# A fused attention and mixture-of-experts layer: the feed-forward half summed in PSUM, with routing weights applied before the down-projection

## The chip, the core and the metric

The kernel runs on one core of a Trainium2 chip. The metric is the device time of one execution in microseconds (us), from the first to the last instruction of the slowest core; here there is only one core. The engines are called as in the profile: PE is TensorE's matmul, PEld its weight load, DVE is VectorE, ACT is ScalarE, POOL is GpSimd, and SP issues the transfers.

## The reference, cut to what matters

```python
# x: 8 batches x 512 tokens x 256
h = layernorm(x) * (1 + ca) + sa
x = x + ga * attention(h)                      # 16 heads of 128, causal
h = layernorm(x) * (1 + cb) + sb
gate = h @ Wg + bg                             # 8 logits per token
vals, ids = top_k(gate, 6);  probs = softmax over the kept six
w = probs[:, :6] * (expert kept)               # six routed experts
g, u = h @ Wgate[n] + bgate[n], h @ Wup[n] + bup[n]       # 256 -> 128 each
routed = sum over n of w[:, n] * ((silu(g) * u) @ Wdown[n] + bdown[n])
shared = silu(h @ Ws_up + bs_up) @ Ws_down + bs_down      # 256 -> 256 -> 256
x = x + gb * (routed + shared)
```

## The kernel before, in words

The program has two blocks, one after the other with a barrier between them: `attention_layer`, which writes its result x1 to DRAM, and `feed_forward_layer`, which reads it. Only the second one is concerned here. It walks the 8 batches (B) in order. A batch has 512 tokens (SEQ), which stand as 4 tiles (NT) of 128 tokens; its 256 features are 2 chunks (DC) of 128. There are two shared hidden blocks (NS) and six routed experts (NE).

Products keep fp32 precision by splitting each operand into a rounded high part and the low rest and multiplying in three passes (`split_product`: hi with hi, hi with lo, lo with hi). ACT writes the high part, and DVE or POOL subtracts it for the low part. An up-product (gate or up projection of one expert, or a shared block) is 6 passes of 512 columns; a down-product of one expert is 12 passes of 256 columns, three for each token tile. The logits, the bias product and the transposes run in plain fp32.

Each engine has its own instruction stream, and it waits in that stream for semaphores of the others; nothing is reordered at run time, so the order written in the code is the order of the work. For each expert n PE makes gate and up products, ACT takes the silu of the gate product (`f_gated`), DVE multiplies by the up product (`glu`, writes `f_hid`), ACT writes the high part (`f_hid_hi`), DVE the low part (`lo`), and PE makes the down-product of the expert one step later. DVE then adds that product, multiplied by the token's routing weight, to a sum in SBUF (`add_expert`, L1078 to L1084, `f_sum`). The routing weight of a token is a per-partition scalar there, since the product has tokens on its partitions.

The routing stands at the head of a batch: logits on PE (L1174), transposes to tokens (L1181), `ranks` and `weights` on DVE, and a transpose of the weights (L1197), which the bias product (L1168) needs. The layer norm of the next batch is done on DVE during experts 1 to 3, its transposes (L1137) on PE after expert 4. POOL makes the low parts of the shared blocks and of the next batch's input (`f_shid_lo`, `ht_lo`), and `finish`: the sum times a gate, plus the residual.

Of the kernel before, what the change touches and what calls it, by code (L numbers as in the profile page):

```python
# [745 lines left out]
def feed_forward_layer(nc, shared, small, x1, down_d, out):  # L746

    psum, stage, mod_t, gates, ident, xin, ht32, ht, xres, y, up_loaded, small_loaded, attention_y_free = shared
    wg, bg, b_gate, b_up, b_sup, b_out = small
# [9 lines left out]
    UP, HID, DOWN = NS + 2 * NE, NS + NE, NE + 1  # L762
    ROUTE = 9
    Y_BANK = (4, 6)
    LOGIT_T_BANK, LOGIT_BANK, WEIGHT_T_BANK = 2, 3, 6

    with ExitStack() as ctx:
# [9 lines left out]

        up = pair_of("f_up", [P, UPS, DC, P])
        down_raw = sb("f_down_raw", [P, NE + NS, D])
        down = pair_of("f_down", [P, NE + NS, D])  # L780
        minus_half = sb("f_minus_half", [P, NT])
# [5 lines left out]
        logit_t = sb("f_logit_t", [NG, SEQ])  # L787
# [10 lines left out]
        weight1 = sb("f_weight1", [P, NT, NE + 1])  # L798
        weight_t = sb("f_weight_t", [NE + 1, SEQ])

        gated = sb("f_gated", [P, 2, SEQ])
        hid32 = sb("f_hid32", [P, 2, SEQ])
        hid = [pair_of(f"f_hid{n}", [P, SEQ]) for n in range(2)]
        shid32 = sb("f_shid32", [P, NS, SEQ])
        shid = [pair_of(f"f_shid{n}", [P, SEQ]) for n in range(NS)]
        f = sb("f_sum", [P, NT, D])
# [3 lines left out]
        xres_loaded = sem("f_xres_loaded")  # L810
        y_free = sem("f_y_free")
# [4 lines left out]
        down_split = sem("f_down_split")  # L816
        ln_chain = sem("f_ln_chain")
# [9 lines left out]
        logit_psum = sem("f_logit_psum")  # L827
        route = sem("f_route")
# [3 lines left out]
        weight_t_psum = sem("f_weight_t_psum")  # L832
        weight_t_ready = sem("f_weight_t_ready")
        up_psum = sem("f_up_psum")
        silu_done = sem("f_silu_done")
        glu_done = sem("f_glu_done")
# [4 lines left out]
        summed = sem("f_summed")  # L841
        f_read = sem("f_f_read")
        y_ready = sem("f_y_ready")
        last_gated = sem("f_last_gated")
# [9 lines left out]
        def y_bank(k):  # L854

            return psum[:, Y_BANK[k]:Y_BANK[k] + 2, :].rearrange("p k (t n) -> p (k t) n", t=2)

# [3 lines left out]
        def _(sp):  # L861
# [6 lines left out]
            sp.sem_inc(y_free, DMA_INC)  # L868
            with sp.Fori(0, B - 2) as b:
                sp.dma_start(xres[:], rows(x1, b)).then_inc(xres_loaded, DMA_INC)  # L870
                sp.wait_ge(ln_psum, b * DC + DC)
                sp.dma_start(xin[:], rows(x1, b + 2)).then_inc(x_loaded, DMA_INC)
                sp.wait_ge(y_ready, b + 1)
                sp.dma_start(rows(out, b), y[:]).then_inc(y_free, DMA_INC)
# [58 lines left out]
        def _(act):  # L933
# [21 lines left out]
            def hi(b, n, dst, src):  # L955
                act.activation(dst[0][:], src, ACT.Copy).then_inc(hid_hi, 1)
# [357 lines left out]
```

## Time and profile before

| what | value |
|---|---|
| time, median of 3 runs | 1782.93 us (1780.31 to 1783.55) |
| span of the profiled execution | 1780.9 us |
| attention block and barrier | 0 to 1442.7 us |
| feed-forward block, 8 batches | 1442.7 to 1780.9 us |
| PE busy, share of the span | 96% |
| DVE, ACT, POOL busy | 68%, 53%, 32% |

The profile is one execution; its span is what the program itself takes, and the lowest of the three timed runs lies 0.6 us under it, the median 2.0 us over it. Busy shares are means over two unlike blocks. A busy PE is one that has a matmul in its pipeline: one pass of 512 columns shows 0.39 us, while the next starts 0.23 us after it.

### The profile page before, as it was taken

How to read it: one execution, taken by the hardware profiler on the slowest of the kernel's cores; microseconds unless marked ns; L12 is line 12 of the kernel's file. 1: busy time of each engine (PE TensorE's matmuls, PEld its weight loads, DVE VectorE, ACT ScalarE, POOL GpSimd, SP SyncE). 2: the span in 40 equal slices, each digit the busy share in tenths (PEclk: the TensorE clock that was granted, in tenths of full speed). 3: DMA queues.
4: the chain of work that ended last, by engine and by line, in shares of the span. 5: the costliest groups of instructions: out<-in, count | busy, mean ns of one | idle time of the engine just before them, and what ended most of it. 6: DMA issues, size and time to landing. Idle time of an engine off the chain costs nothing. (4 is left out here: it accounts for less than half of the span.)

```text
span 1780.9 us, 34423 instructions
## 1 busy us (share of the span) xinstructions
PE 1705.5 (96%) x10744; PEld 1528.4 (86%) x10744; DVE 1213.9 (68%) x2992; ACT 952.5 (53%) x2177; POOL 561.8 (32%) x729
## 2 busy tenths in 40 slices
PE   6899999999999999999999999999999979999997
PEld 5899889989998999899989998999899957777776
DVE  5666766676667666766676667666766677777676
ACT  5555555556555555555555555555555554444333
POOL 3332432242233233333233233233333222222221
PEclk9899999999999999999999999999999999999999
DMA  7100010000000000100010001000000011111101
GB/s 266 54 0 0 2 34 0 0 23 12 0 0 27 8 0 0 35 0 0 0 35 0 0 0 35 0 0 0 25 0 0 0 60 36 35 47 35 35 24 36
DMA packets 28685, 38.50 MB, mean 22 GB/s; under 512 B 1783, under 2 KB 26366, under 8 KB 28414
## 3 DMA queue, kind: packets, MB, share of 16 engines
q1 hardware_dynamic: 28670, 38.31, 6.6%
q8 instruction: 8, 0.13, 0.0%
q14 instruction: 7, 0.06, 0.0%
HBM read 29.92 MB, written 8.39 MB: 22 GB/s over the span
## 5 line engine op out<-in xcount | busy, mean ns | idle before, releaser
L302 POOL TENSOR_SCALAR probs<-probs,inv_sum 128x256 f32<-128x256 f32 (+2 forms) x384 | 179.0, 483 | 705.9 <-DVE inv_sum L533 705.9
L380 ACT ACTIVATE probs<-probs,neg_max 128x256 f32<-128x256 f32 (+3 forms) x512 | 283.1, 554 | 154.4 <-DVE neg_max L526 154.4
L559 DVE TENSOR_TENSOR pt_lo<-psum,pt_hi 128x512 fp32r<-128x512 f32 (+1 forms) x384 | 207.4, 596 | 94.1 <-ACT pt_hi L396 90.0
L396 ACT ACTIVATE pt_hi<-psum 128x512 fp32r<-128x512 f32 (+1 forms) x384 | 174.4, 527 | 137.6 <-PE psum L701 137.6
L526 DVE CUSTOM_DVE_ANT_0 probs<-psum,mask 128x256 f32<-128x256 f32 (+3 forms) x512 | 220.6, 486 | 12.3 <-PE psum L584 12.2
L584 PE MATMUL psum<-ht_hi,ws_hi 128*128 128x512 f32 x512 | 202.4, 395 | 1.9 <-POOL ht_lo L196 1.9
L584 PE MATMUL psum<-ht_lo,ws_hi 128*128 128x512 f32 x512 | 201.6, 394 | 0.0
L584 PE MATMUL psum<-ht_hi,ws_lo 128*128 128x512 f32 x512 | 200.8, 392 | 0.0
L555 DVE TENSOR_TENSOR v_lo<-psum,v_hi 128x512 fp32r<-128x512 f32 x128 | 87.8, 690 | 160.8 <-ACT v_hi L389 160.8
L701 PE MATMUL psum<-ident,probs 128*128 128x128 f32 x1280 | 164.3, 275 | 24.8 <-DVE v_lo L555 24.8
L584 PE MATMUL psum<-kt_hi,qt_hi 128*128 128x256 f32 (+3 forms) x512 | 178.9, 349 | 1.4 <-DVE kt_lo L466 1.4
L389 ACT ACTIVATE v_hi<-psum 128x512 fp32r<-128x512 f32 x128 | 76.6, 599 | 192.3 <-PE psum L584 192.3
L288 POOL TENSOR_TENSOR ws_lo<-wqk,ws_hi 128x512 fp32r<-128x512 f32 x129 | 167.1, 1296 | 19.6 <-POOL ws_hi L286 18.0
L584 PE MATMUL psum<-kt_lo,qt_hi 128*128 128x256 f32 (+3 forms) x512 | 168.7, 329 | 0.0
L584 PE MATMUL psum<-kt_hi,qt_lo 128*128 128x256 f32 (+3 forms) x512 | 167.6, 327 | 0.0
L701 PEld LDWEIGHTS psum<-ident,probs 128*128 128x128 f32 x1280 | 144.5, 141 | 26.4 <-DVE v_lo L555 26.4
L584 PE MATMUL psum<-pt_lo,v_hi 128*128 128x512 f32 (+3 forms) x512 | 165.0, 322 | 0.0
L584 PE MATMUL psum<-pt_hi,v_hi 128*128 128x512 f32 (+3 forms) x512 | 163.6, 320 | 1.1 <-DVE pt_lo L559 1.1
L584 PE MATMUL psum<-pt_hi,v_lo 128*128 128x512 f32 (+3 forms) x512 | 164.5, 321 | 0.0
L584 PE MATMUL psum<-wo_hi,z_hi 128*128 (+1 forms) x512 | 143.4, 280 | 2.0 <-DVE z_lo L508 2.0
L466 DVE SCALAR_TENSOR_TENSOR kt_lo<-psum,kt_hi 128x512 fp32r<-128x512 f32 x128 | 88.5, 692 | 81.1 <-ACT kt_hi L351 81.0
L584 PE MATMUL psum<-wv_hi,ht_lo 128*128 (+1 forms) x512 | 143.8, 281 | 0.0
(159 smaller groups left out, 4367.0 us busy)
## 6 DMA issues: line engine op xcount, KB each, us to landing
xin<-in_x SPq DMA_DIRECT2D x8, 512.0 KB, 3.5
xres<-in_x SPq DMA_DIRECT2D x8, 512.0 KB, 4.5
x_dram<-y SPq DMA_DIRECT2D x8, 512.0 KB, 3.2
xin<-x_dram SPq DMA_DIRECT2D x8, 512.0 KB, 3.8
xres<-x_dram SPq DMA_DIRECT2D x8, 512.0 KB, 4.2
wqk<-in_wqk SPq DMA_DIRECT2D x1, 3584.0 KB, 18.2
block_out<-y SPq DMA_DIRECT2D x7, 512.0 KB, 3.2
stage<-in_wv SPq DMA_DIRECT2D x4, 512.0 KB, 10.8
```

The lines of the kernel that those rows point to most:

```text
L288: pool.tensor_tensor(ws[1][:], src, ws[0][:], ALU.subtract).then_inc(w_staged, 1)
L302: pool.tensor_scalar(row, row, inv_sum[:, odd, t:t + 1], 1.0, ALU.mult, ALU.mult).then_inc(p_norm, 1)
L380: act.activation(row, row, ACT.Exp, bias=neg_max[:, odd, t:t + 1], scale=-1.0, accum_out=row_sum[:, odd, t:t + 1]).then_inc(p_exp, 1)
L389: act.activation(v[0][:, 2 * half:2 * half + 2, :].rearrange("p t n -> p (t n)"), psum[:, V_BANK[half], :], ACT.Copy).then_inc(v_hi, 1)
L396: act.activation(pt[0][:, n * 4 * P:n * 4 * P + T_WIDTH[n]], psum[:, T_BANK[odd][n], 0:T_WIDTH[n]], ACT.Copy).then_inc(t_hi, 1)
L466: dve.scalar_tensor_tensor(out=dst[1][:], in0=psum[:, QK_BANK[1 - odd][n], :], scalar=(-SCALE, 1.0)[n], in1=dst[0][:], op0=ALU.mult, op1=A ...
L526: dve.tensor_tensor_reduce(out=probs[:, odd, tile_at(t):tile_at(t + 1)], in0=psum[:, S_BANK[odd][t], S_COL[t]:S_COL[t] + width], in1=mask[ ...
L555: dve.tensor_tensor(out, psum[:, V_BANK[half], :], hi, ALU.subtract).then_inc(v_split, 1)
L559: dve.tensor_tensor(pt[1][:, at], psum[:, T_BANK[odd][n], 0:T_WIDTH[n]], pt[0][:, at], ALU.subtract).then_inc(t_split, 1)
L584: last = pe.matmul(out, stationary(s), moving(m), start=start and n == 0, stop=stop and n == len(PASSES) - 1, skip_group_check=skip)
L701: last = pe.transpose(psum[:, T_BANK[odd][n], col + (t - j) * P:col + (t - j + 1) * P], probs[:, odd, tile_at(t) + j * P:tile_at(t) + (j + ...
```

## The change

The attention block stays. In the feed-forward block, all eight batches are written out instead of looped, and:

- The routing weight is applied to the hidden activations (hidden units on partitions, tokens along the row) and no longer to the down-product. For that the weight of each expert must stand on all 128 partitions. The weights are split, transposed to rows (`weight_transposes`) and copied by ACT (`route_rows`); for each expert a product with a selection matrix `pick` spreads its row over 128 partitions in PSUM bank 7, and ACT copies that to `f_wb` (`spread`, on PE and on ACT). There is one PSUM bank for it, so a product waits for the copy of the one before.
- POOL multiplies the silu by that weight (`weigh`) before DVE's `glu`.
- All down-products, the shared one and the bias product (now in the rounded type) add up in two PSUM banks (`f`); `add_expert`, `add_shared` and `f_sum` are gone. DVE reads the finished sum (`gate_output`), and the next batch's shared down-product waits for that read (`f_read`).
- The logits use the split operands in 4 passes and are made one batch ahead: `logits_read`, `ranks` and `weights` of batch b+1 stand inside batch b. The input of the next batch has a second buffer, and its layer norm stands two batches ahead.
- The shared blocks' low parts move from POOL to DVE; POOL keeps the input's low part and the residual. The down-products of experts 4 and 5 move into the next batch.

```diff
         @block.gpsimd
...
+            def weigh(b, n):
+                pool.wait_ge(wb_ready, b * NE + n + 1)
+                pool.wait_ge(silu_done, b * HID + NS + n + 1)
+                pool.tensor_tensor(gated[:, n % LAG, :], gated[:, n % LAG, :], wb[b % 2][:, n, :], ALU.mult)\
+                    .then_inc(weighted, 1)
+
+            def add_residual(b):
+                pool.wait_ge(f_read, b + 1)
                 pool.wait_ge(xres_loaded, b * DMA_INC + DMA_INC)
...
+            for b in range(B):
+                if b + 1 < B:
+                    ht_split_lo(b + 1)
+                for n in range(NE):
+                    weigh(b, n)
+                    if n == 0 and b >= 1:
+                        add_residual(b - 1)
...
         @block.scalar
...
+            def route_rows(b):
+                act.wait_ge(w_rows_psum, b + 1)
...
+                act.activation(w_stack[:], psum[0:STACK, MISC[0], :], ACT.Copy).then_inc(w_rows_ready, 1)
+
+            def spread(b, n):
+                act.wait_ge(wb_psum, b * NE + n + 1)
...
+                act.activation(wb[b % 2][:, n, :], psum[:, MISC[1], :], ACT.Copy).then_inc(wb_ready, 1)
...
+            for b in range(B):
+                for m in range(NS):
+                    shared(b, m)
...
+                if b + 1 < B:
+                    ht_evacuate(b + 1)
+                for n in range(NE):
+                    if b or n >= 2:
+                        silu(b, n)
+                    if n == (2 if b else 3) and b + 1 < B:
+                        route_exp(b + 1)
+                    if n >= 4 and b >= 1 and b + 1 < B:
+                        spread(b + 1, 3 * n - 11)
+                    hi(b, n)
+                    if n == (3 if b else 5) and b + 1 < B:
+                        route_rows(b + 1)
+                    if n >= 4 and b >= 1 and b + 1 < B:
+                        spread(b + 1, 3 * n - 10)
+                    if n in (3, 4) and b >= 1 and b + 1 < B:
+                        spread(b + 1, 3 * n - 9)
+                if b == 0:
+                    for n in range(NE):
+                        spread(1, n)
...
         @block.vector
...
+            for b in range(B):
+                for m in range(NS):
+                    shared_lo(b, m)
+                glu(b, 0)
+                lo(b, 0)
+                if b >= 1:
+                    gate_output(b - 1)
+                glu(b, 1)
+                lo(b, 1)
+                if b + 1 < B:
+                    logits_read(b + 1)
+                    ranks(b + 1)
+                glu(b, 2)
+                lo(b, 2)
+                if b + 1 < B:
+                    weights(b + 1)
...
         @block.tensor
...
+            for b in range(B):
+                shared_up(b, 0)
...
+                shared_up(b, 1)
+                if b >= 1:
+                    if b + 1 < B:
+                        layer_norm_transposes(b + 1)
+                    down_product(b - 1, NE - 2)
+                expert_up(b, 0)
+                if b >= 1:
+                    down_product(b - 1, NE - 1)
+                expert_up(b, 1)
+                if b == 0:
+                    weight_transposes(0)
+                    for n in range(NE):
+                        spread(0, n)
+                    layer_norm_transposes(1)
+                if b >= 1 and b + 1 < B:
+                    logits(b + 1)
+                shared_down(b)
+                if b >= 1 and b + 1 < B:
+                    logit_transposes(b + 1)
+                down_product(b, 0)
+                for n in range(2, NE):
+                    expert_up(b, n)
...
```

On POOL, one batch of the loop before, from the second low part of the shared blocks to the residual (L915 and L918 are `finish` of the same batch):

```order
L908 TENSOR_TENSOR f_shid_lo<-f_shid,f_shid_hi 128x512 [waits f_hid_hi]
...
L899 TENSOR_TENSOR f_rstd<-f_mv,f_minus_half 128x4 [waits f_ln_var]
L903 TENSOR_TENSOR ht_lo<-ht,ht_hi 128x1024 [waits f_ht_hi]
...
L58 ISA [waits f_summed]
L915 ISA [waits f_y_free]
L915 TENSOR_TENSOR y<-f_sum,gates 128x1024
L58 REGISTER_ALU [waits f_xres_loaded]
L918 TENSOR_TENSOR y<-y,xres 128x1024 [waits f_f_read]
```

And one batch now (L910 is the low part of the next batch's input, L915 `weigh`, L921 `add_residual` of the batch before):

```order
L910 TENSOR_TENSOR ht_lo<-ht,ht_hi 128x1024 [waits f_ht_hi]
L915 TENSOR_TENSOR f_gated<-f_gated,f_wb 128x512 [waits f_silu_done,f_wb_ready]
L921 TENSOR_TENSOR y<-y,xres 128x1024 [waits f_xres_loaded,f_f_read]
L915 TENSOR_TENSOR f_gated<-f_gated,f_wb 128x512 [waits f_silu_done,f_wb_ready] x3
L906 TENSOR_TENSOR f_rstd<-f_mv,f_minus_half 128x4 [waits f_ln_var]
L915 TENSOR_TENSOR f_gated<-f_gated,f_wb 128x512 [waits f_silu_done,f_wb_ready] x2
```

The low part of the next batch's input stood behind the layer norm's rstd, during the experts, and stands ahead of the first `weigh` now; the residual of the batch before stands between the first and the second `weigh`.

On DVE before, experts 0 and 1 of a batch (L1067 is `glu`, L1024 `lo`, L1080 `add_expert` of expert 0; the ranks stand ahead of the first row):

```order
L1067 SCALAR_TENSOR_TENSOR f_hid<-psum,b_up,f_gated 128x512 [waits f_silu_done]
...
L1060 TENSOR_TENSOR f_weight<-f_kept,f_inv_total 128x4x6 [waits f_weight_ready]
L1024 TENSOR_TENSOR f_hid_lo<-f_hid,f_hid_hi 128x512 [waits f_hid_hi]
...
L1066 REGISTER_ALU [waits f_up_psum]
L1067 SCALAR_TENSOR_TENSOR f_hid<-psum,b_up,f_gated 128x512 [waits f_silu_done]
...
L993 BN_STATS f_stats<-xin 128x6 [waits f_x_loaded]
...
L1024 TENSOR_TENSOR f_hid_lo<-f_hid,f_hid_hi 128x512 [waits f_hid_hi]
...
L1074 REGISTER_ALU [waits f_f_read,f_summed]
L1080 TENSOR_SCALAR f_sum<-psum,f_weight 128x256 [waits f_down_psum,f_weight_ready]
```

And in a batch now, from the shared blocks' low parts (L1105) to the first rows of the next batch's ranks (L1110 is `glu`, L1115 `lo`, L1125 `gate_output` of the batch before, L1054 `logits_read`):

```order
L1105 TENSOR_TENSOR f_shid_lo<-f_shid,f_shid_hi 128x512 [waits f_hid_hi] x2
L1110 SCALAR_TENSOR_TENSOR f_hid<-psum,b_up,f_gated 128x512 [waits f_weighted,f_up_psum]
L1115 TENSOR_TENSOR f_hid_lo<-f_hid,f_hid_hi 128x512 [waits f_hid_hi]
L1125 TENSOR_TENSOR y<-psum,gates 128x512 [waits f_y_free,f_down_psum]
...
L1110 SCALAR_TENSOR_TENSOR f_hid<-psum,b_up,f_gated 128x512 [waits f_weighted,f_up_psum]
L1115 TENSOR_TENSOR f_hid_lo<-f_hid,f_hid_hi 128x512 [waits f_hid_hi]
L1054 TENSOR_SCALAR f_logit_t<-psum,bg 16x512 [waits f_logit_t_psum]
L1058 COPY f_logit<-psum 128x64 [waits f_logit_psum]
```

The logits of the next batch are read behind the low part of expert 1, and each `glu` waits for POOL (`f_weighted`) where it waited for ACT (`f_silu_done`). On PE the transposes of these logits wait for that read, and the code above has them between the shared down-product and expert 0's down-product.

## Rows read from the trace of the kernel before

**Rows 1.** Stretches: length, busy PE, PEld, DVE, ACT, POOL (counts), clock, DMA share, GB/s.
```profile
1442.70:1490.40 47.70, 43.45 (x220) 31.64 (x220) 36.49 (x71) 24.03 (x30) 12.86 (x11) 0.96 0.21 67
1490.40:1736.60 246.20, 235.43 (x1251) 186.49 (x1252) 183.90 (x402) 103.82 (x144) 65.74 (x37) 0.97 0.12 36
1736.60:1780.90 44.30, 35.32 (x190) 29.13 (x188) 29.86 (x57) 13.76 (x20) 6.06 (x4) 0.92 0.12 36
```

**Rows 2.** Chain that ended last, 1530 to 1781: start, length, engine, line.
```profile
1532.28 7.09 PE psum L1129 x30
...
1541.73 15.77 PE psum L1129 x84
1557.50 0.87 PE psum L1137 x8
...
1566.29 0.62 PE psum L1168 x2
...
1570.06 1.81 PE psum L1174 x4
...
1573.46 0.34 PE psum L1181 x4
...
1583.25 14.20 PE psum L1129 x84
...
1777.65 0.69 DVE y L1123
```

**Rows 3.** The same view of two single batches.
```profile
1528.40:1570.00 41.60, 39.83 (x211) 31.57 (x210) 30.71 (x67) 17.52 (x24) 10.99 (x6) 0.96 0.12 38
1570.00:1610.00 40.00, 38.23 (x210) 30.20 (x210) 30.46 (x67) 17.47 (x24) 10.99 (x6) 1.00 0.13 39
```

**Rows 4.** Groups by line, 1440 to 1781: busy, mean ns, idle before them.
```profile
L1067 DVE SCALAR_TENSOR_TENSOR f_hid<-psum,b_up,f_gated 128x512 f32<-128x512 f32 x48 | 35.9, 748 | 26.0 <-PE psum L1129 15.5 <-ACT f_gated L967 10.5
L1024 DVE TENSOR_TENSOR f_hid_lo<-f_hid,f_hid_hi 128x512 fp32r<-128x512 f32 x48 | 33.1, 689 | 14.7 <-ACT f_hid_hi L956 14.7
L967 ACT ACTIVATE f_gated<-psum,b_gate 128x512 f32<-128x512 f32 x48 | 33.0, 689 | 28.2 <-PE psum L1129 27.9
...
L908 POOL TENSOR_TENSOR f_shid_lo<-f_shid,f_shid_hi 128x512 fp32r<-128x512 f32 x16 | 22.1, 1401 | 0.0
...
L1089 DVE TENSOR_TENSOR f_sum<-psum,f_sum 128x512 f32<-128x512 f32 x16 | 10.3, 686 | 28.8 <-PE psum L1168 28.8
...
L967 ACT ACT_TABLE_LOAD x8 | 10.3, 1283 | 0.1
L938 ACT ACTIVATE ht<-psum,mod_t 128x512 f32<-128x512 f32 x14 | 10.1, 775 | 2.8 <-PE psum L1137 2.8
...
L1029 DVE TENSOR_SCALAR f_logit_t<-psum,bg 8x512 f32<-8x512 f32 x8 | 5.9, 738 | 0.6
```

**Rows 5.** Groups by shape, ACT and POOL, 100 to 1400 (attention block).
```profile
L422 ACT ACTIVATE z_hi<-psum 128x512 fp32r<-128x512 f32 x119 | 70.8, 595 | 7.1 <-PE psum L584 7.1
...
L288 POOL TENSOR_TENSOR ws_lo<-wqk,ws_hi 128x512 fp32r<-128x512 f32 x120 | 154.8, 1290 | 18.2 <-POOL ws_hi L286 17.1
```

**Rows 6.** DVE, ACT and POOL in order of time, 1561 to 1564: start, length.
```profile
1561.25 0.75 DVE L1067 SCALAR_TENSOR_TENSOR f_hid<-psum,b_up,f_gated 128x512 f32<-128x512 f32 x1 [1.33 <-PE psum L1129]
...
1562.03 0.63 ACT L956 ACTIVATE f_hid_hi<-f_hid 128x512 fp32r<-128x512 f32 x1 [1.56 <-DVE f_hid L1067]
1562.57 1.04 ACT L944 ACTIVATE ht_hi<-ht 128x1024 fp32r<-128x1024 f32 x1
...
1563.69 2.38 POOL L903 TENSOR_TENSOR ht_lo<-ht,ht_hi 128x1024 fp32r<-128x1024 f32 x1 [13.48 <-ACT ht_hi L944]
```

**Rows 7.** POOL and DVE in order of time, 1533 to 1539.
```profile
1533.17 2.42 POOL L918 TENSOR_TENSOR y<-y,xres 128x1024 f32<-128x1024 f32 x1
...
1533.23 2.64 DVE L1036 TENSOR_TENSOR f_equal<-f_logit 128x256 f32<-128x256 f32 x1
1538.75 0.43 DVE L1045 TENSOR_TENSOR f_above<-f_above,f_equal 128x256 f32<-128x256 f32 x1
```

More of the change, by code:

```diff
@@ L746, in feed_forward_layer @@
 def feed_forward_layer(nc, shared, small, x1, down_d, out):
[L751 to L752 removed]
+    psum, stage, mod_t, gates, ident, xin, ht32, ht_first, xres, y, up_loaded, small_loaded, attention_y_free = shared
+    wg, bg, b_gate, b_up, b_sup, b_raw = small
     B, SEQ, D = x1.shape
@@ L984, in _, with ht_evacuate @@
-            with act.Fori(0, B - 1) as b:
-                batch(b)
-            batch(B - 1, last=True)
+            act.wait_ge(small_loaded, len(small) * DMA_INC)
+            def ht_evacuate(b):
+                if b >= 2:
+                    act.wait_ge(ht_split, b - 1)
+                for c in range(DC):
+                    act.wait_ge(ln_psum, (b - 1) * DC + c + 1)
+                    act.activation(ht32[:, c, :], psum[:, MISC[c], :], ACT.Identity,
+                                   bias=mod_t[:, 2 * DC + c, b:b + 1],
+                                   scale=mod_t[:, 3 * DC + c, b:b + 1]).then_inc(ht32_ready, 1)
+                act.wait_ge(ht32_ready, (b - 1) * DC + DC)
+                if b >= 2:
+                    act.wait_ge(up_psum, (b - 1) * UP)
+                act.activation(ht[b % 2][0][:], ht32[:], ACT.Copy).then_inc(ht_hi, 1)
@@ new lines, in gate_output @@
+            def gate_output(b):
+                dve.wait_ge(down_psum, b * DOWN + DOWN)
+                if b >= 1:
+                    dve.wait_ge(y_free, b * DMA_INC)
+                for k in range(2):
+                    at = slice(k * NT // 2, (k + 1) * NT // 2)
+                    gate = gates[:, b:b + 1, D:2 * D].to_broadcast([P, NT // 2, D])
+                    last = dve.tensor_tensor(y[:, at, :], f[:, at, :], gate, ALU.mult)
+                last.then_inc(f_read, 1)
+            dve.wait_ge(consts, 4)
@@ L1139, in layer_norm_transposes, with logits @@
                     last.then_inc(ln_psum, 1)
-            def up_product(k, bank):
-                if k == 0 or k in UP_ENDS:
+            def logits(b):
+                if b >= 1:
+                    pe.wait_ge(ht_split, b)
+                for c in range(DC):
+                    for m in range(2):
+                        last = pe.matmul(psum[:, MISC[0], :], wg2[:, c, :], ht[b % 2][m][:, c, :],
+                                         start=c == 0 and m == 0, stop=c == DC - 1 and m == 1)
+                last.then_inc(logit_t_psum, 1)
@@ new lines, in shared_down @@
+            def shared_down(b):
+                pe.wait_ge(shid_split, b * NS + NS)
+                pe.wait_ge(w_rows_ready, b + 1)
+                if b == 0:
+                    pe.wait_ge(down_split, 2)
+                else:
+                    pe.wait_ge(f_read, b)
+                for t in range(NT):
+                    for m in range(NS):
+                        split_product(f[:, t, :], lambda s: shid[m][s][:, t * P:(t + 1) * P],
+                                      lambda k: down[k][:, NE + m, :], t % 2 == 0 and m == 0, False, skip=True)
+                    last = pe.matmul(f[:, t, :], w_stack[:, t * P:(t + 1) * P], b_stack[:], start=False, stop=False,
+                                     skip_group_check=True)
+                last.then_inc(down_psum, 1)
```

455 lines of the change are left out of this document (229 added, 226 removed).

## The prediction, made blind

> **What bounds the kernel now.** I read the stretches first, then the chain of work that ended last, then the groups of the feed-forward block, and last DVE, ACT and POOL in order of time. The attention block is the same in both kernels, so only the 338.2 us from 1442.7 on count. Counted from the first shared silu of one batch to that of the next, they are 47.7 us up to batch 1, 246.2 us for six batches (41.0 each) and 44.3 us for the last [rows 1]. In the middle stretch PE is busy for 235.4 of 246.2 us and the others far less: PE sets the pace. The chain says the same: it runs through PE passes, 30 up passes in 7.09 us (0.236 each) and 36 up and 48 down passes in 14.20 us, which leaves (14.20 - 36 x 0.236) / 48 = 0.119 for a down pass [rows 2]. The same 84 passes also occur with 15.77 us; that batch has a mean granted clock of 0.96 and takes 41.6 us, the other 1.00 and 40.0 us [rows 2, 3]. So one stretch at the half level, 1.2 of 2.4 GHz, costs 1.6 us here.
>
> **What the change takes from PE.** Per batch: 14 up-products of 6 passes (84 x 0.236 = 19.8), 96 down passes (11.4), 4 rounded bias passes (0.5, where the plain fp32 ones take 0.62 each), 4 logit passes of 512 columns (0.9 where 1.81 stands now), the transposes (0.34 for the logits, 0.87 for the layer norm, and an estimate of 0.5 for the weights) and 6 spreading passes (1.4). That is 35.7 us where 41.0 pass now [rows 1, 2]. If PE still set the pace, a batch would gain 5.3 us.
>
> **What it puts in a row instead.** In the new order I find one closed chain through ACT, POOL, DVE and PE. ACT takes silu(n+1) only after hi(n), hi(n) waits for glu(n), glu(n) for weigh(n), and weigh(n) for silu(n). One such link of silu, weigh, glu and hi is 0.69 + 1.40 + 0.75 + 0.63, and the hand-overs seen are 0.03 from DVE to ACT and 0.08 from ACT to POOL [rows 4, 6]; with 0.2 for the four of them a link takes 3.65. The trace has no such product on POOL; the same shape and operand count took 1.40 in `f_shid_lo` and 1.29 in the attention block [rows 4, 5]. I take 1.40, the nearer one, and 1.29 as the lower bound. Spreading copies have no row either; a PSUM copy of this shape took 0.60 [rows 5]. The chain of one batch, from the end of hi(5) of the batch before:
>
> - ACT: last spreading copy 0.60, two shared silus and two shared high parts 2.64, two layer-norm evacuations 1.55 less 0.1 of overlap, ht_hi 1.04, hand-overs 0.15 [rows 4 to 6]: 5.9.
> - POOL: ht_lo, now ahead of every weigh, 2.38 + 0.08: 8.35.
> - Expert 0: weigh, glu, hi, lo with 0.69 for lo: 3.65, so 12.0.
> - DVE: gate_output of the batch before, two pieces of 0.69 with some overlap, 1.2. POOL: add_residual 2.42 + 0.08 [rows 7], ahead of weigh(1): 15.7.
> - Expert 1 with lo: 19.35.
> - DVE: logits_read, 0.74 in its old form, less 0.1 of overlap; PE: transposes 0.34 and a hand-over of 0.1: 20.45.
> - PE: expert 0's down-product 1.4 and the gate product of expert 2, 6 passes and a drain of 0.2, 1.6: 23.45.
> - Expert 2: 27.1. The table load for silu after the exp 1.28, expert 3: 32.05.
> - ACT: route_rows 0.6; PE: first spreading pass and gate product of expert 4, 1.9; the link of expert 4: 38.2.
> - ACT: a spreading copy 0.6; PE: spread and gate product of expert 5, 1.9; its link: 44.35.
>
> The ranks are not in this sum: DVE has them done about 4 us after the transposes, before weigh(2) ends. That holds if the 2.64 us of `f_equal` are not its own length: the trace shows it during a 2.42 us add on POOL, while another DVE op over 256 elements took 0.43 [rows 7]. In the new order POOL is idle during the ranks. The Trainium skill, SBUF — State Buffer, section "Who interferes with whom", says that a DVE instruction with two SBUF inputs and a GpSimd instruction that reads SBUF exclude each other for the whole instruction; the trace agrees with the 2.64 beside 0.43. That rule speaks against a change that gives POOL six more products per batch. If `f_equal` and its like were long by themselves, the ranks would end 3.6 us later and add up to 2 us to a batch, 12 us in all.
>
> PE has 35.7 us of work in 44.35, so it stands still for 8.6: at the shared down-product for `f_read` (it arrives about 10.95, the read ends 13.2), at the logit transposes (from 16.5 to 19.95, with expert 0's ready down-product queued behind them), and about 1 us each at the weights' transposes, the first and the fourth spread. With 1.8 us of idle in a batch PE now falls to the half level in some batches, for the 1.6 us above [rows 3]. The 3.0 us of PE work behind the logit transposes lie on the chain, so this costs between 0 and 3.0; a stretch costs 1.6 where all of it is on the path, and part of it can fall on passes that have time, so I take 1.0. A batch: 45.3. The transfers cost nothing: the next input is loaded behind the layer-norm transposes, some 30 us ahead of its statistics, and the DMA engines are 12% busy [rows 1].
>
> **The first batch** has the routing of two batches in a row. From 1442.7: the selection matrix, the small splits and the zeroes are some 13 short DVE ops, 3.8 in all, so the logits come at 1446.5; with PE at the half level, the logits, the first shared product, its transposes, the ranks (DVE also splits the up-weights against POOL's down-weights) and the weights are ready at about 1460.4. Weight rows 1461.8. Then six spreads one by one, pass, drain and copy 1.17 to 1.37 each: 1469.5. Layer-norm transposes, evacuation, ht_hi and ht_lo: 1475.8. Experts 0 and 1 to lo(1): 1481.6. Down-product, gate and up product, logits, transposes: 1488.1; ranks 1492; expert 2 and silu 3, exp and weights of batch 1: 1497.6; experts 3 to 5: 1507.6; six spreads one by one again: 1515.8; the first shared product and its silu: 1517.7. So 75 us where 47.7 pass now [rows 1], 70 to 80 with the clock.
>
> **The last batch** has no routing, layer norm or ht: shared part 2.7, silu(0) to lo(0) 4.35, gate_output 1.2, shared down-product 3.4, 3.0 for down and gate product, four links 14.6, lo(5) 0.7, down-product 1.7, and the end: two gates and two adds 2.75, and the transfer 2.55, as the last add at 1777.65 + 0.69 to 1780.9 shows [rows 2]. Sum 37.0 where 44.3 pass now.
>
> **Sum.** 1442.7 + 75 + 6 x 45.3 + 37.0 = 1826.5 us of span, 45.6 more than 1780.9. The median of the runs lies 2.0 above the span, so I predict 1828 us.
>
> **The rivals.** *PE keeps the pace*: the waits for `f_read` and for the logits' read come in time, and a batch takes PE's 35.7. For it: PE is 96% busy now [rows 1] and loses 5 us. Against it: nothing in the order lets gate_output pass lo(0), or the logits' read pass lo(1), and both lie behind POOL's ht_lo. 1442.7 + 75 + 6 x 35.7 + 37 + 2 = 1771. It decides where the chain is under 37.8 us, the break-even of the sum above; I'd have to be wrong by 6.5 us in 44. *Shorter links*: overlaps that I missed take 3 to 7.5 us from a batch, down to the break-even; 1783 to 1810. For it speaks that POOL's spans are rough, against it that nearly every term is a row of its own. *More at the half level*: with a fifth of the batch idle in pieces, PE works at 1.2 GHz over most of what lies on the chain (the gate products of experts 2, 4 and 5, 6.8 us): 6 more per batch, 1442.7 + 80 + 6 x 50 + 38 + 2 = 1863. *The table load* costs more than its 1.28: here it ends and the next activation follows without a gap [rows 4]. The Trainium skill, ScalarE: Activation LUTs, section "What ACT_TABLE_LOAD costs", adds a drain of about 1.4 to it; no drain is to be seen beside the 0.1 us of idle before 8 loads in this trace. It would be 1.4 per batch, an estimate of 1837 by that page.
>
> **How the numbers follow.** The closed chain as above, 1810 to 1849, 0.75, the table load's 1.4 in it at 0.03; shorter links 0.08, with 0.03 of it near the break-even; PE keeps the pace 0.08; more at the half level 0.09. The range 1803 to 1849: below, 1.29 per product (0.7 per batch), no half level (1.0), the first batch 70, the last 36, which gives 1811, and half of the shorter links; above, 3.0 at the half level and 80 for the first batch, 1845, and the 0.6 per batch that the ranks may cost. It holds 0.8; the rest is on either side. About 0.2% (3.6 us) is what a measurement can tell from no change; faster by more has 0.08, within it 0.03, slower 0.89.
>
> **What would show it.** In the changed profile: about 45 us from one first shared silu to the next; PE's waits at the logit transposes for DVE's logits_read, 3 us or more each batch, and at the shared down-product for gate_output; DVE's longest waits for POOL's weigh; PE busy well under 90% in this block and its clock under 0.97; POOL's ht_lo and add_residual on the chain; spreads in a row of six twice, in batch 0 alone. The prediction is wrong if PE has no wait over 2 us in a middle batch, if weigh takes well under 1.2, or if the gate products of experts 2 to 5 start without waiting for ACT.

## The result, and the profile after

Changed kernel: 1833.3 us, median of four runs (1832.8 to 1835.5). Kernel before, beside it: 1783.1 us. Ratio 1.029, 95% interval 1.0275 to 1.0304: the change costs 50 us. Predicted were 1828 us with a range of 1803 to 1849. The time is close, but PE's work, its waits and the last batch were mis-sized, and a mark that was to refute the prediction was met; the section on the prediction takes these up.

The stretches of [rows 1] again, cut at the first shared silu of each batch (columns as there); the first three are the first batch, six middle batches, and the last, the other two are single batches as in [rows 3]:

```profile
1442.70:1516.47 73.77, 52.60 (x211) 38.78 (x212) 35.29 (x97) 33.34 (x45) 18.61 (x18) 0.78 0.14 43
1516.47:1790.06 273.59, 247.35 (x1261) 194.52 (x1261) 109.92 (x287) 114.41 (x174) 81.57 (x53) 0.96 0.11 33
1790.06:1831.80 41.74, 34.44 (x202) 29.41 (x200) 14.26 (x21) 10.56 (x17) 10.03 (x7) 0.97 0.12 38
1561.46:1605.52 44.06, 39.61 (x211) 31.01 (x210) 18.85 (x51) 19.07 (x30) 13.84 (x9) 1.00 0.12 36
1605.52:1652.19 46.67, 42.52 (x211) 33.55 (x210) 18.87 (x51) 19.07 (x30) 13.84 (x9) 0.93 0.11 35
```

Against before, the first batch pays 26.1 us (73.8 for 47.7), the six middle ones 27.4 (45.6 each for 41.0), and the last gives 2.6 back. So half of the loss falls in one batch out of eight, where PE's mean granted clock is 0.78, for 0.96 before. In the middle PE is busy for 90% of the time, not for the 96% of before.

The chain of waits through one middle batch (start, length, engine and name, line; pieces left out lie between):

```profile
1566.69 0.56 POOL f_ht_lo L910
...
1569.07 1.30 POOL f_gated L915
...
1573.90 2.37 POOL y L921
1576.27 1.25 POOL f_gated L915
...
1579.75 0.66 DVE f_logit_t L1054
...
1580.45 0.42 PE psum L1226 x4
1580.87 3.00 PE psum L1200 x18
...
1584.72 1.30 POOL f_gated L915
...
1589.67 1.29 POOL f_gated L915
...
1592.38 0.58 ACT f_w_stack L972
...
1593.00 0.49 PE psum L1240
1593.50 1.60 PE psum L1200 x6
...
1595.94 1.30 POOL f_gated L915
...
1599.39 0.47 PE psum L1240
1599.86 1.60 PE psum L1200 x6
```

The view counts only 0.56 us of ht_lo, which lasts 2.43, and leaves out expert 0's glu, hi, lo and gate_output, which lie between the product at 1569.07 and add_residual at 1573.90. It is the chain of the prediction, piece for piece: ht_lo, the product with the weight, add_residual, the product of expert 1, the logits' read, PE for expert 0's down-product and expert 2's gate product, then expert after expert. Three groups by line (columns as in [rows 4]) give its sizes:

```profile
L915 POOL TENSOR_TENSOR f_gated<-f_gated,f_wb 128x512 f32<-128x512 f32 x48 | 62.0, 1293 | 147.8 <-ACT f_gated L993 147.8
L1110 DVE SCALAR_TENSOR_TENSOR f_hid<-psum,b_up,f_gated 128x512 f32<-128x512 f32 x48 | 36.0, 750 | 158.4 <-POOL f_gated L915 158.4
L921 POOL TENSOR_TENSOR y<-y,xres 128x1024 f32<-128x1024 f32 x7 | 16.6, 2376 | 24.7 <-DVE y L1125 24.7
```

All of DVE's 158.4 us of idle before glu is put down to POOL's product, which takes 1.293 us on the mean, the lower value that the prediction had for it. What did not come as forecast are PE's waits (who waited <- for whom: us in total, times, longest), here over the six middle batches:

```profile
PE psum L1226 <- DVE f_logit_t L1054: 9.6, 6, 1.6
PE psum L1240 <- ACT f_w_stack L972: 7.9, 6, 1.3
PE psum L1200 <- DVE y L1125: 6.0, 6, 1.0
PE psum L1240 <- ACT f_wb L978: 1.6, 6, 0.3
PE psum L1233 <- DVE f_w_cols L1101: 1.1, 4, 0.3
```

Some 4.4 us a batch, where 8.6 were predicted. Either PE has more work than the sum gave it and all but sets the batch itself, or the chain sets it and PE's extra work only fills gaps. The experiments were chosen to tell these two apart, and to find the price of each part.

### The profile page after: what moved, and what is told of

Read it like the earlier page. It is cut to its first block and busy times, and to the rows that moved or that the text cites. A ratio compares the mean times of both kernels' runs of the same rounds, so it can differ in the third digit from the quotient of the medians.

```text
span 1831.8 us, 33908 instructions
## 1 busy us (share of the span) xinstructions
PE 1726.5 (94%) x10760; PEld 1544.4 (84%) x10760; DVE 1122.9 (61%) x2866; ACT 969.4 (53%) x2219; POOL 587.4 (32%) x757
## 5 line engine op out<-in xcount | busy, mean ns | idle before, releaser
L584 PE MATMUL psum<-wv_lo,ht_hi 128*128 (+1 forms) x512 | 143.7, 281 | 0.0
```

Of the source, the lines that this page charges most:

```text
L584: last = pe.matmul(out, stationary(s), moving(m), start=start and n == 0, stop=stop and n == len(PASSES) - 1, skip_group_check=skip)
```

## The experiments

Each kernel was timed beside the kernel before. "First", "middle" and "last" are the stretches above, in the profiled execution.

| kernel | us | ratio to before, 95% | first | middle, each | last |
|---|---|---|---|---|---|
| the change | 1833.3 | 1.029 (1.0275 to 1.0304) | 73.8 | 45.6 | 41.7 |
| two_banks | 1822.8 | 1.0233 (1.0216 to 1.025) | 67.7 | 44.8 | 41.7 |
| logits_early | 1816.2 | 1.0196 (1.0179 to 1.0213) | 73.7 | 42.5 | 41.6 |
| pool_late | 1809.9 | 1.016 (1.0143 to 1.0177) | 75.7 | 41.4 | 41.7 |
| weigh_dve | 1796.7 | 1.0086 (1.0069 to 1.0103) | 70.1 | 40.2 | 40.6 |
| no_spread | 1776.1 | 0.9976 (0.9966 to 0.9985) | 70.5 | 36.7 | 40.5 |
| full_rows | 1782.6 | 1.0005 (0.9995 to 1.0014) | 70.4 | 38.0 | 38.8 |
| full_spread | 1789.7 | 1.0038 (1.0026 to 1.0051) | 73.9 | 38.8 | 40.4 |
| full_rows_pool | 1833.6 | 1.0284 (1.0266 to 1.0302) | 77.7 | 45.3 | 39.2 |
| down_late | 1837.1 | 1.0318 (1.0291 to 1.0344) | 73.7 | 45.6 | 41.7 |
| combined | 1768.2 | 0.9921 (0.9904 to 0.9937) | 60.6 | 37.4 | 38.8 |
| best | 1759.6 | 0.9868 (0.9851 to 0.9885) | 60.5 | 36.0 | 38.9 |
| best2 | 1756.8 | 0.9854 (0.9836 to 0.9872) | 57.8 | 36.0 | 38.9 |

Where the edit doesn't reach it, the first batch still moves by 2 to 4 us from one kernel's profile to the next (73.7 and 75.7, 70.4 and 73.9); so a few us there prove nothing by themselves, while the last five middle batches of a kernel repeat within 0.4 us wherever all five have the full clock.

**two_banks.** Spreads alternate between two PSUM banks.

```diff
...
-                if n >= 1:
-                    pe.wait_ge(wb_ready, b * NE + n)
-                pe.matmul(psum[:, MISC[1], :], pick[:, n, :], w_stack[:], start=True, stop=True).then_inc(wb_psum, 1)
+                if n >= 2:
+                    pe.wait_ge(wb_ready, b * NE + n - 1)
+                pe.matmul(psum[:, MISC[(n + 1) % 2], :], pick[:, n, :], w_stack[:], start=True, stop=True).then_inc(wb_psum, 1)
```

> The six spreading passes in a row go alternately to two PSUM banks, so that a pass no longer waits for the copy of the one before it. If the serial spreads of the first batch are part of its extra 26 us: the spacing falls from 1.24 to 1.54 us to ACT's copy of about 0.62, 3.6 us for the first row of six and 4.5 for the second, and the 0.27 that PE waits at the fourth spread of a middle batch goes six times: 1833.3 - 8.1 - 1.6, about 1823.5. If these rows lie beside other work (the layer norm of batch 1 in the first, the last down-products in the second): within 2 us of 1833.

It came to 1822.8, as the first theory had it. The first batch is 6.1 us shorter, and PE's waits there for the copies of the spread rows fall from 7.8 to 1.7 us: these rows are part of its loss of 26 us, not the most of it. The other 5 us lie in the middle: 0.27 of wait per batch, and less time at the half level.

**logits_early.** DVE reads the transposed logits out of PSUM earlier, ahead of glu(1).

```diff
                     gate_output(b - 1)
+                    if b + 1 < B:
+                        logits_read(b + 1)
                 glu(b, 1)
                 lo(b, 1)
                 if b + 1 < B:
-                    logits_read(b + 1)
+                    if b == 0:
+                        logits_read(b + 1)
                     ranks(b + 1)
```

> DVE reads the transposed logits right behind gate_output, ahead of glu(1) and lo(1). If the closed chain through lo(1) sets the batch: PE's wait of 1.6 us at the logit transposes goes in six batches, and the half level comes a little less often: 1833.3 - 9.6, about 1822 to 1824. If another path of the same length stands behind it (hi(1) for silu(2), the routing rows for the first spread): the 1.6 us appear there as a new wait, and the time stays within 2 us of 1833.

It gave 17.1 us, nearly twice the 9.6 of the waits. A middle batch takes 42.4 with the clock at 1.00 in all of the last five:

```profile
1601.99:1644.37 42.38, 39.45 (x211) 30.97 (x210) 18.78 (x51) 19.07 (x30) 13.79 (x9) 1.00 0.13 38
```

That is 1.65 less than the 44.06 of a batch at full clock, so the wait went and no new one took its place; the rest is the half level. In the changed kernel, in the batch that took 46.67, PE stands still before the logit transposes and then runs the next 5.5 us at 0.50, 1.2 GHz (stretches, columns as in [rows 1]):

```profile
1623.00:1624.20 1.20, 0.00 (x0) 0.00 (x0) 1.11 (x2) 0.05 (x1) 0.00 (x0) 1.00 0.86 283
1624.20:1629.70 5.50, 5.22 (x21) 4.80 (x22) 3.08 (x13) 0.00 (x0) 0.00 (x0) 0.50 0.09 33
```

The 18 passes on the chain behind that wait take 3.00 us in the batch shown first and here

```profile
1625.09 5.43 PE psum L1200 x18
```

which is 2.43 of the 2.61 us between the two batches. The same wait of 1.6 us is there in both; one batch kept the full clock and the other lost it. Without that wait none of the last five lost it.

**pool_late.** POOL takes ht_lo behind weigh(0) and add_residual behind weigh(1).

```diff
-                if b + 1 < B:
+                if b == 0:
                     ht_split_lo(b + 1)
                 for n in range(NE):
                     weigh(b, n)
-                    if n == 0 and b >= 1:
+                    if n == 0 and b >= 1 and b + 1 < B:
+                        ht_split_lo(b + 1)
+                    if n == 1 and b >= 1:
                         add_residual(b - 1)
```

> POOL takes ht_lo behind weigh(0) and add_residual behind weigh(1). If it is these two that hold up the experts: weigh(0) is 1.7 us earlier and weigh(1) 5 us, so both PE's wait for f_read (1.0) and that for the logits' read (1.6) go: 1833.3 - 6 x 2.6, about 1818. If PE's own work (39.5 us busy of 44.0) is what holds up the rest, the same: no more than 1818 less what the clock gives back, not the 5 us per batch of POOL's two operations (1803). If DVE's operations beside POOL's two long ones stretch, as f_above did from 0.42 to 2.44 us beside f_down_lo: about 1830 or more.

1809.9: the first theory, and the clock on top as in logits_early. A middle batch now is

```profile
1601.74:1643.03 41.29, 39.41 (x211) 30.96 (x210) 20.30 (x51) 19.15 (x31) 13.86 (x9) 1.00 0.13 39
```

It falls from 44.06 to 41.3, by little more than the 2.6 of the two waits and not by the 5 that POOL's two operations last: PE has 39.4 us of work in it, and its wait of 1.3 for the weight rows stays.

**weigh_dve.** The product with the weight runs on DVE ahead of glu.

```diff
...
-                pool.tensor_tensor(gated[:, n % LAG, :], gated[:, n % LAG, :], wb[b % 2][:, n, :], ALU.mult)\
-                    .then_inc(weighted, 1)
...
+                dve.tensor_tensor(gated[:, n % LAG, :], gated[:, n % LAG, :], wb[b % 2][:, n, :], ALU.mult)\
+                    .then_inc(weighted, 1)
+
             def glu(b, n):
+                weigh(b, n)
...
```

> The product with the routing weight runs on DVE ahead of glu, not on POOL; POOL keeps ht_lo and add_residual. If the chain through POOL sets the batch: each link is about 0.7 us shorter, lo(1) comes about 5 us earlier, and PE's waits for f_read, the logits' read and the weight rows go (1.0, 1.6, 1.3): about 4 us in six batches and 3 in the first, 1833.3 - 27, about 1806. If PE's own 39.5 us and the granted clock set the batch and the waits are only where the rest shows, it can't be below 1442.7 + 72 + 6 x 39.5 + 41 + 2 = 1795. If POOL's product is hidden: within 3 us of 1833.

1796.7, 9 us better than expected, again with the clock at 1.00:

```profile
1552.97:1593.19 40.22, 39.38 (x211) 31.09 (x210) 25.17 (x57) 19.17 (x29) 6.56 (x3) 1.00 0.13 40
```

Now PE all but sets the pace, 39.4 busy of 40.2, and a middle batch is shorter than the 41.0 of before. On DVE the product takes 0.69 us, but 2.36 in expert 0 of this batch, where it starts beside POOL's ht_lo. What remains over 1783 lies in the first batch. But PE's 39.4 is 3.7 above the 35.7 that the prediction gave its work.

**no_spread.** On top of weigh_dve, without the spreading passes and copies from batch 2 on; those batches use the spread weights of batches 0 and 1 again.

```diff
             def spread(b, n):
...
+                if b >= 2:
+                    pe.sem_inc(wb_psum, 1)
+                    return
                 pe.matmul(psum[:, MISC[1], :], pick[:, n, :], w_stack[:], start=True, stop=True).then_inc(wb_psum, 1)
```

> On top of weigh_dve, batches 2 to 7 leave out the spreading passes and the PSUM copies and use the spread weights of batches 0 and 1 again; transposes and weight rows stay. If six spreading passes cost PE the 1.4 us that the prediction gave them: 1796.7 - 6 x 1.4, about 1788. If each costs 0.62, as the starts of the passes around it in the changed kernel's trace say, and the 0.5 of wait at the first goes too: 1796.7 - 6 x 4.2, about 1772.

1776.1: 20.6 us less, 3.5 a batch, where the prediction's 1.4 for six passes would have made it 8.4 us. PE's busy time falls by 3.65 a batch, so a spread costs it about 0.6, as the starts of passes around it say; PE's wait for the weight rows stays (0.5 before, 0.6 here).

**full_rows.** On top of weigh_dve, zero rows up to 128.

```diff
-        b_stack = sb("f_b_stack", [STACK, D], F32R)
+        b_stack = sb("f_b_stack", [P, D], F32R)
-        pick = sb("f_pick", [STACK, NE, P], F32R)
-        w_stack = sb("f_w_stack", [STACK, SEQ], F32R)
+        pick = sb("f_pick", [P, NE, P], F32R)
+        w_stack = sb("f_w_stack", [P, SEQ], F32R)
...
+            zero = zeros[:].rearrange("p c n -> p (c n)")
...
+            for k in range(SEQ // (DC * P)):
+                dve.tensor_copy(w_stack[:, k * DC * P:(k + 1) * DC * P], zero).then_inc(padded, 1)
```

> On top of weigh_dve, the selection matrix, the weight rows and the bias stack are padded with zero rows from 40 to 128, so that every pass in the stretch works over 128 rows; same sums. If the 0.38 beyond a pass's 0.24 comes from going from 128 rows to 40 and back: 6 x 0.38 for the spreads and some 0.7 for the four bias passes, 3 us in each of six batches, less 1.7 for the padding in the first: 1796.7 - 16, about 1781. If it comes from the pass itself or its place between other products: 1796.7 + 1.7, about 1798.

1782.6, 14.1 us faster with 88 rows of zeros more in every such pass, as the first theory had it. A middle batch has 3.3 us less PE work than the 39.4 of weigh_dve:

```profile
1589.45:1627.26 37.81, 36.01 (x211) 30.79 (x211) 25.16 (x57) 18.94 (x30) 6.57 (x3) 1.00 0.14 42
```

PE in order of time around a spread, in the changed kernel (40 rows):

```profile
1594.68 0.40 PE L1200 MATMUL psum<-ht_hi,f_up_lo 128*128 128x512 f32 x1
1595.01 0.49 PE L1240 MATMUL psum<-f_w_stack,f_pick 40*128 40x512 f32 x1
1595.43 0.50 PE L1200 MATMUL psum<-ht_hi,f_up_hi 128*128 128x512 f32 x1
1595.77 0.39 PE L1200 MATMUL psum<-ht_lo,f_up_hi 128*128 128x512 f32 x1
```

and in full_rows (128 rows):

```profile
1580.03 0.40 PE L1209 MATMUL psum<-ht_hi,f_up_lo 128*128 128x512 f32 x1
1580.27 0.39 PE L1249 MATMUL psum<-f_w_stack,f_pick 128*128 128x512 f32 x1
1580.50 0.40 PE L1209 MATMUL psum<-ht_hi,f_up_hi 128*128 128x512 f32 x1
1580.73 0.39 PE L1209 MATMUL psum<-ht_lo,f_up_hi 128*128 128x512 f32 x1
```

From the last up pass before the spread to the second one behind it, 1.09 us pass in the first and 0.70 in the second: 0.39 is the price of going from 128 rows to 40 and back. The weight loads (PEld) of the changed kernel at that place show where:

```profile
1594.45 0.19 PEld L1200 LDWEIGHTS psum<-ht_hi,f_up_lo 128*128 128x128 f32 x1
1595.01 0.18 PEld L1240 LDWEIGHTS psum<-f_w_stack,f_pick 40*128 40x128 f32 x1 [0.36 <-issue]
1595.43 0.19 PEld L1200 LDWEIGHTS psum<-ht_hi,f_up_hi 128*128 128x128 f32 x1 [0.24 <-issue]
```

A load of the same size as its neighbours lies one pass ahead of its product (1594.45 for 1594.68). The load of the 40 rows, and the first one of 128 rows behind it, start with their own product: they are not taken ahead. (So a weight load can overlap the product that is written ahead of it; the products keep the written order.) The Trainium skill, TensorE: Matmul & The Clock Gate, section "Step-by-step: what each phase is for", says that loads are pulled ahead of running products where the row groups don't conflict or the second weight buffer takes them; which of these fails here, no run shows. The load itself is no longer (0.18 and 0.19). The page's section "Why this matters for your kernels" gives a single product of 32 rows the time of one of 128; in these runs a pass of 40 rows between passes of 128 costs 0.39 more, and the measurement decides.

**full_spread.** The zero rows for the spreads alone; against full_rows the bias product goes back to 40 rows:

```diff
-                    last = pe.matmul(f[:, t, :], w_stack[:, t * P:(t + 1) * P], b_stack[:], start=False, stop=False,
+                    last = pe.matmul(f[:, t, :], w_stack[0:STACK, t * P:(t + 1) * P], b_stack[:], start=False, stop=False,
```

> weigh_dve with zero rows for the spreading passes alone; the four bias passes of a batch stay at 40 rows. If each change between 40 and 128 rows costs alike: most of the 2.4 us per batch of full_rows is the six spreads' and the last batch keeps its 40.6: 1796.7 + 1.5 - 6 x 1.6 to 6 x 2.3, 1784 to 1789. If it is the bias passes, as the last batch of full_rows suggests with 1.8 us less and no spread in it: 1796.7 + 1.5 - 6 x 0.6, 1794 or more.

1789.7, just above the first range, with a first batch 3.8 us longer than in weigh_dve; the middle batch gives the share cleanly. PE's busy time in it is 39.4 in weigh_dve, 37.3 here, 36.1 in full_rows: 2.0 for six spreads and 1.2 for four bias passes, 0.3 each for both kinds. So each change of rows costs about alike, as the first theory had it; a batch gets 1.4 shorter and not 2.0, as PE waits 0.5 more in it.

**full_rows_pool.** The zero rows of full_rows in the changed kernel, the weighing left on POOL. This run decides between chain and PE.

> The changed kernel, weighing on POOL as it was, with the zero rows of full_rows: PE has about 3 us less of work in a batch, 36 of 44. If the closed chain through POOL sets the batch, as predicted: only what PE does on the chain gets shorter, two spreads of 0.4 each and what lies ahead of the shared down-product; waits grow by the rest, and the half level stays or comes oftener: 1833.3 - 6 x 0.8 - 1.8 of the last batch + 1.5 of padding, 1827 to 1831. If PE's own 39.5 us set the batch and its waits are only what is left over: 3 us in each of six batches, 1833.3 - 18 - 1.8 + 1.5, about 1815.

1833.6: nothing gained, and above the range of the first theory, with 3.5 us less PE work per batch at the same clock. Where PE waited 4.4 us a batch, it now waits 7.2, nearly the 8.6 of the prediction:

```profile
PE psum L1235 <- DVE f_logit_t L1056: 18.0, 6, 3.0
PE psum L1209 <- DVE y L1127: 9.5, 6, 1.7
PE psum L1249 <- ACT f_w_stack L974: 8.3, 6, 1.7
PE psum L1249 <- ACT f_wb L980: 6.4, 6, 1.1
```

The batches take 45.0 to 45.4 at 0.96, like this one, and 46.2 at 0.93:

```profile
1610.82:1655.81 44.99, 37.60 (x212) 32.15 (x211) 18.88 (x51) 18.92 (x31) 13.81 (x9) 0.96 0.12 36
```

The closed chain sets the batch: work taken from PE turns into waits. At the same clock a batch is about 0.5 us shorter (45.6 at 0.96 and 46.6 at 0.93 in the changed kernel), but the half level is in every batch, so the mean gains only 0.3, for the 2.3 of the same edit on weigh_dve. The last batch gains 2.5 us, and the first is 3.9 longer, of which the edit explains about 1.5; the rest is within what first batches move by.

**down_late.** POOL's split of the down-weights waits for the ranks of batch 0.

```diff
+            pool.wait_ge(route, 7)
             for k in range(2):
                 pool.wait_ge(down_hi, k + 1)
```

> The changed kernel with one edit: POOL's split of the down-weights, 4.8 us, starts only after the ranks of batch 0. If POOL's product is what stretches DVE's f_logit sum to 1.34 us and f_above to 2.44: they take 0.19 and 0.42, the ranks of batch 0 come 3.2 us earlier and the first batch is 3 us shorter: about 1830. If they are long by themselves: 1833 to 1835. If the split, then ending about 1459 to 1463, stretches DVE's up-weight split and the layer norm of batch 1 in turn: between the two.

1837.1: no gain, so the expected 1830 failed. Two of its four times are 1833.3 (the profiled one) and 1833.6, as in the changed kernel, and two 1840.7 and 1842.1; what adds 8 us to these no profile shows. The first half of the expectation holds. In the changed kernel, two DVE sums of the ranks run beside POOL's split:

```profile
1450.29 4.81 POOL L926 TENSOR_TENSOR f_down_lo<-f_down_raw,f_down_hi 128x1024 fp32r<-128x1024 f32 x2 [6.07 <-ACT f_down_hi L947]
```

```profile
1451.47 1.34 DVE L1061 TENSOR_TENSOR f_logit<-f_logit 128x32 f32<-128x32 f32 x1
1452.95 2.44 DVE L1066 TENSOR_TENSOR f_above<-f_logit 128x256 f32<-128x256 f32 x1
```

and in down_late, with POOL idle then, the same two, and a third that POOL's split now meets:

```profile
1450.82 0.19 DVE L1062 TENSOR_TENSOR f_logit<-f_logit 128x32 f32<-128x32 f32 x1
1451.15 0.42 DVE L1067 TENSOR_TENSOR f_above<-f_logit 128x256 f32<-128x256 f32 x1
1456.61 1.88 DVE L1094 TENSOR_TENSOR f_w_raw<-f_kept,f_inv_total 128x24 f32<-128x24 f32 x1
```

The ranks are done 3.8 us earlier, 3.2 of it by the shorter operations. DVE then waits 2.25 us for the exp, which ACT has queued behind the two shared silus; with the 1.88 the weights are ready at 1459.1 instead of 1458.9. The stall moved to ACT and to another operation beside POOL's split.

**combined.** weigh_dve, two_banks, full_rows and down_late in one kernel; batch 1's spreads go between products instead of in one row, part of PE's side of which is (against the changed kernel):

```diff
-                    if n == (3 if b else 5) and b + 1 < B:
+                    if n == (3 if b else 4) and b + 1 < B:
                         weight_transposes(b + 1)
...
-                    for n in range(NE):
+                    for n in range(1, 4):
                         spread(1, n)
```

> weigh_dve, two_banks, full_rows and down_late together, and in batch 0 the weight rows of batch 1 one expert earlier, with batch 1's spreads between the products of expert 5 and of the shared part instead of in one row. If the terms add: middle batches 40.2 - 3 = 37.2, the first 70 - 7.5 for two banks - 3 for the early rows - 3 for the late split + 1.7 for the padding = 58, the last 40: 1442.7 + 58 + 6 x 37.2 + 40 + 2, about 1766. If padding brings nothing: about 1784, level with the kernel before. If the first batch is held by the layer norm of batch 1 and not by the spreads: 1775 to 1795.

**best.** Without down_late, with logits_early; POOL's split is late here because ACT's part of it is, behind the first silus. In ACT's order (against combined):

```diff
+                    if n == 3 and b >= 1 and b + 1 < B:
+                        route_rows(b + 1)
                     hi(b, n)
-                    if n == (3 if b else 4) and b + 1 < B:
-                        route_rows(b + 1)
+                    if n == 4 and b == 0:
+                        route_rows(1)
```

> combined, with: the logits' read early as in logits_early; in the middle batches the weight rows copied ahead of hi(3), the layer-norm statistics behind lo(3); in the first batch the gate weights and logits ahead of selection matrix, padding and bias stack, the down-weights' split behind the first silus, and the layer norm of batch 1 ahead of the last up-weights' split. If the remaining waits of a middle batch (0.45, 0.5) go: 37.15 to 36.2. If the first batch is held by that prologue: 60.6 to about 55. Both: 1768.2 - 5.7 - 5.6, about 1757. If the first batch is held by something else: about 1762.

**best2.** Three moves more, on DVE and POOL (against best):

```diff
+            layer_norm_statistics(1)
             weights(0)
...
             layer_norm_apply(1)
+            for m in range(NS):
+                shared_lo(0, m)
...
+            layer_norm_rstd(1)
             for k in range(2):
                 pool.wait_ge(down_hi, k + 1)
```

> best with three moves in the first batch: the layer-norm statistics of batch 1 on DVE while it waits for the exp, POOL's rstd ahead of the split of the down-weights, and the low parts of the shared hidden values ahead of the last up-weights' split. The chain of best runs from POOL's split (4.69 us, to 1463.2) through rstd, apply, the last split and the shared low parts to the shared down-product at 1469.1. If these set the first batch: the shared down-product starts at 1465 to 1466, 1759.6 - 3.5, about 1756. If ht_lo of batch 1 or the spreads of batch 0 stand behind them: 1758 to 1760.

The three came to 1768.2, 1759.6 and 1756.8, for about 1766, 1757 and 1756 expected. The middle batch of best2 has a PE without waits to speak of:

```profile
1573.28:1609.01 35.73, 35.38 (x212) 30.80 (x211) 25.20 (x57) 18.95 (x30) 7.23 (x3) 1.00 0.15 45
```

That is the 35.7 a batch that the prediction's rival "PE keeps the pace" had named. As a whole best2 is 26 us (1.5%) faster than the kernel before. In best, the middle came as expected, the first batch did not: it stayed at 60.5. POOL's split of the down-weights (4.69 us, to 1463.2) lay on its chain, and best2's three moves took 2.6 of it.

## Why the prediction came near, and where it was wrong

**The chain, right.** Its steps, in us from the end of hi(5), as predicted and as measured in the batch of 44.06:

| end of | predicted | measured |
|---|---|---|
| ht_hi | 5.9 | 5.5 |
| ht_lo | 8.35 | 8.0 |
| lo(0) | 12.0 | 11.55 |
| add_residual | 15.7 | 15.2 |
| lo(1) | 19.35 | 18.7 |
| logit transposes | 20.45 | 19.8 |
| gate product of expert 2 | 23.45 | 22.8 |
| hi(2) | 27.1 | 26.5 |
| hi(3) | 32.05 | 31.4 |
| hi(4) | 38.2 | 37.7 |
| hi(5) | 44.35 | 44.07 |

That it sets the batch is shown from both sides: shortened (pool_late, weigh_dve) the batch follows, and with PE's work shortened (full_rows_pool) it hardly does.

**The product on POOL, mis-sized by little.** 1.29, not 1.40; the same shape in the attention block [rows 5] was the nearer row.

**PE's work, wrong.** 39.6 busy, not 35.7. The step that failed priced the six spreads like up passes (1.4) and the four bias passes at 0.5, from the length of an ordinary pass. Each of the ten has 40 rows between passes of 128 and costs about 0.3 to 0.4 more. The rest of the step was right: with those passes padded, PE is busy for 35.4 to 35.6 us in a middle batch of best2.

**PE's waits, wrong through that.** 1.6 at the logit transposes for 3.45, 1.0 at the shared down-product for 2.25; "well under 90%" busy is 90%. "The prediction is wrong if PE has no wait over 2 us" was met, with a time within 0.3%: a mark on PE's waits tests PE's work, not the chain. full_rows_pool, with less work on PE, comes nearer to the forecast waits (3.0 and 1.6 on the mean).

**The half level, too small.** 45.6 on the mean less the chain's 44.05 is 1.55 a batch, for the 1.0 taken, inside its bounds 0 to 3.0. The 18 passes behind the logit transposes give 8.0 of the 9.2 us that this makes over six batches.

**The ranks, right.** They take 3.0 us, from 1580.9 to 1583.9, with POOL idle, for the forecast 4; `f_equal` takes 0.42 of it, for 2.64 beside POOL's add [rows 7]. By the Trainium skill, SBUF — State Buffer, section "Who interferes with whom", DVE instructions with two SBUF inputs and POOL's reads exclude each other; down_late agrees, with 0.42 for 2.44.

**The table load, right.** The load in expert 3 starts at 1587.55, 0.02 behind hi(2), and silu(3) at 1588.85: 1.28 and no drain.

**The first batch, right within 1.2, in part by luck.** 73.8 for 75; the spreads end at 1468.7 and 1514.2 for the 1469.5 and 1515.8 forecast. Between them the errors cancel: the weights of batch 1 are ready 3.7 us early (1493.9 for 1497.6), and from there to the end of the second row of spreads 20.4 us pass for 18.2, with a granted clock of 0.64 from 1500 on. Of the 26 us over before, the edits of combined took back 13, those of best2 16; how much of the rest belongs to which cause is not shown.

**The last batch, wrong by 4.7.** 41.7 for 37.0. The sum let the chain run to the end; in truth PE does, from the shared down-product on:

```profile
1799.94 0.94 PE psum L1200 x6
...
1804.83 15.48 PE psum L1200 x90
```

The shared down-product takes 4.9, not 3.4, for its four bias passes (with them padded, the last batch is 39.2, at a clock of 1.00 for 0.97). The 90 passes behind it take 15.5 where 3.0 and three links gave 13.95: an expert is 12 up and 12 down passes, 12 x 0.236 + 12 x 0.119 = 4.26, longer than the link of 3.65. And expert 0's gate product came 1.4 us after ACT was ready for it. The term should have been the larger of link and PE work, not the link.

**The sum.** First batch -1.2, six batches +1.8, last +4.7: 1831.8 of span for 1826.5. The chain, which carries most of the sum, came 0.3 us per batch under the forecast; the half level came 0.55 over it, so these two cancel in part.

**A bound of a rival, wrong.** The prediction let "PE keeps the pace" decide where the chain is under 37.8 us. PE would set the pace only under its own 35.7; between the two the chain still sets a batch that is shorter than before.

What stays open: why the clock falls in some batches and not in others behind the same 1.6 us of wait, and what in the loads' order keeps the load of 40 rows from being taken ahead.

## What to carry to other kernels

When work leaves the bounding engine, trace the closed chain of the new order first: here 3 us of PE work per batch were worth 14 us in all once the chain was short, and nothing while it was long. An operation of another step, put on a slow engine ahead of the product that everybody waits for (ht_lo, add_residual), puts its whole length on that chain; what moving it gives back ends where the next bound begins (2.8 of some 5 us a batch in pool_late). And for each stretch take the larger of the chain and the engine's work: the bound can change in the last batch.

## What the hardware showed that was not expected

- A product over 40 rows between products over 128 cost 0.39 us more than the same product padded with zero rows; padding ten such passes a batch took 14.1 us off the kernel with the short chain.
- A wait of 1.6 us of PE was followed in four batches of six by a stretch at 1.2 GHz (clock 0.50), where 18 passes took 4.6 or 5.4 us instead of 3.0. Removing it was worth 17.1 us, of which the wait itself was 9.6.
- A DVE operation with two SBUF inputs that started beside a running POOL operation took longer at the places read: 1.34 us for 0.19, 2.44 for 0.42, 1.88 for 0.18, and 2.36 for 0.69 in weigh_dve.
